# Stack rows reordered, residual rows stored in two halves, first query load on another queue

## The diff under test

In all three stacks the row of depth d and term t moves from 16 t + d to 6 d + t, so each of the six loads writes 16 partitions six apart instead of 16 neighbouring ones; `ek_scratch` is stored in the new order. `e_full` is loaded right after its six stores. `h` is stored in two halves, each when its synthesis is done. The six loads of the first `q2` stack are issued by ScalarE after slice 11 instead of by the sync engine.

```diff
             for t in range(len(K_TERMS)):
-                sp.dma_start(ek_dram[t * HD:(t + 1) * HD, :], ek3[:, K_TERMS[t], :]).then_inc(ext_sent, 16)
-
-            sp.wait_ge(norm_done, ROWS + 1)
-            sp.dma_start(h_dram.rearrange("(t p j) c -> p t j c", t=HALF, j=ROWS), h_sb[:, :, :, :]).then_inc(h_sent, 16)
+                sp.dma_start(ek_dram.rearrange("(d t) x -> t d x", t=len(K_TERMS))[t], ek3[:, K_TERMS[t], :]
+                             ).then_inc(ext_sent, 16)
+            sp.wait_ge(ext_sent, 16 * len(K_TERMS))
+            sp.dma_start(e_full[:, :], ek_dram).then_inc(e_in, 16)
+
+            for t in range(HALF):
+                sp.wait_ge(h_ready, t + 1)
+                sp.dma_start(h_dram.rearrange("(t p j) c -> t p j c", t=HALF, j=ROWS)[t], h_sb[:, t, :, :]).then_inc(h_sent, 16)
...
-            for i in range(STACKED + 1):
+            for i in range(len(slices)):
                 send(i)
-            sp.wait_ge(ext_sent, 16 * len(K_TERMS))
-            sp.dma_start(e_full[:, :], ek_dram).then_inc(e_in, 16)
-            send(STACKED + 1)
-            all_sent(STACKED)
-            for t, n in enumerate(Q_TERMS):
-                sp.dma_start(q2[t * HD:(t + 1) * HD, :, :, :, :].rearrange("d h b q i -> d h (b q i)"),
-                             q_dram[0, n, :, :].rearrange("(h d) x -> d h x", d=HD)).then_inc(stack_in, 16)
-            for i in range(STACKED + 2, len(slices)):
-                send(i)
-            sp.wait_ge(h_sent, 16)
+            sp.wait_ge(h_sent, 16 * HALF)
...
             synthesise(0)
+            dve.engine_nop().then_inc(h_ready, 1)
             normalise(0)
             synthesise(1)
+            dve.engine_nop().then_inc(h_ready, 1)
...
             for i in range(HALF_SLICES, len(slices)):
                 high(i)
+                if i == STACKED + PSLOTS - 1:
+
+                    for j in range(PSLOTS):
+                        act.wait_ge(parts_sent[j], 16 * (STACKED // PSLOTS))
+                    for t, n in enumerate(Q_TERMS):
+                        act.dma_start(q2[t:STACK:len(Q_TERMS), :, :, :, :].rearrange("d h b q i -> d h (b q i)"),
+                                      q_dram[0, n, :, :].rearrange("(h d) x -> d h x", d=HD)).then_inc(stack_in, 16)
...
         def load_q(eng, w, first, end, t):
-            return eng.dma_start(q2[t * HD:(t + 1) * HD, first:end, :, :, :].rearrange("d h b q i -> d h (b q i)"),
+            return eng.dma_start(q2[t:STACK:TERMS, first:end, :, :, :].rearrange("d h b q i -> d h (b q i)"),
...
-                    sp.dma_start(k2[t * HD:(t + 1) * HD, u % KSLOTS, :, :].rearrange("d b k -> d (b k)"),
+                    sp.dma_start(k2[t:STACK:TERMS, u % KSLOTS, :, :].rearrange("d b k -> d (b k)"),
```

More of the change, by code:

```diff
@@ L138, in tokens_stage @@
         h_sent = sem("h_sent")
+        h_ready = sem("h_ready")
         ext_split = sem("ext_split")
```

## The program it belongs to

```python
q, k, v = proj(Wq, bq), proj(Wk, bk), proj(Wv, bv)        # of layernorm(h)
scores = (einsum('bhqd,bhkd->bhqk', q, k) + einsum('bhqd,qkd->bhqk', q, rel_k[idx])) / sqrt(hd)
w = softmax(scores)
out = einsum('bhqk,bhkd->bhqd', w, v) + einsum('bhqk,qkd->bhqd', w, rel_v[idx])
```

## Baseline

| what | value |
|---|---|
| median of three runs | 916.54 us |
| profiled execution's own time | 919.82 us |
| its span | 918.2 us |
| busy share of TensorE (matmul) | 73% |
| busy share of VectorE | 63% |
| busy share of ScalarE | 42% |
| busy share of GpSimd | 34% |
| mean DMA rate over the span | 91 GB/s |

### One profiled run, no edit

One profiled execution on the slowest core, in us unless ns is written; L12 is line 12 of the kernel. 1 busy time (PEld: TensorE's weight loads), 2 busy tenths in 40 slices (PEclk: granted clock), 3 DMA queues, 4 the chain that ended last, 5 costly groups with the idle time before them and its releaser, 6 DMA issues. The chain is left out here.

```text
span 918.2 us, 15537 instructions
## 1 busy us (share of the span) xinstructions
PE 667.9 (73%) x5864; PEld 504.7 (55%) x5864; DVE 574.0 (63%) x922; ACT 389.8 (42%) x607; POOL 315.6 (34%) x328
## 2 busy tenths in 40 slices
PE   0026915987866899688885576089799799999994
PEld 0013414975654689566664465056566566666663
DVE  6886505777766037699911455358668578787781
ACT  0052300644433345255531244056646466666661
POOL 5202403013213410512124504334544445555554
PEclk9999766579888885799999676589989899999999
DMA  9104494115354410422213903800444234231000
GB/s 230 43 0 157 134 135 124 34 30 93 72 80 64 87 31 1 136 73 70 54 42 107 361 5 127 171 25 18 172 164 148 60 141 170 98 106 30 26 21 1
DMA packets 42049, 83.61 MB, mean 91 GB/s; under 512 B 8629, under 2 KB 28687, under 8 KB 39288
## 3 DMA queue, kind: packets, MB, share of 16 engines
q1 hardware_dynamic: 34968, 62.92, 25.3%
q0 software_dynamic: 7008, 19.69, 8.4%
HBM read 64.28 MB, written 19.23 MB: 91 GB/s over the span
## 5 line engine op out<-in xcount | busy, mean ns | idle before, releaser
L1364 PE MATMUL psum<-w1p,xt 128*128 128x512 f32 x552 | 155.7, 419 | 24.1 <-DVE xt L1668 24.1
L1661 DVE TENSOR_TENSOR w1p<-w1s,w1p 128x2048 fp32r<-128x2048 f32 x46 | 129.2, 2810 | 46.3 <-ACT w1p L1465 46.3
L1364 PEld LDWEIGHTS psum<-w1p,xt 128*128 128x128 f32 x552 | 100.8, 196 | 57.0 <-DVE xt L1668 28.2
L919 DVE TENSOR_REDUCE negm<-ps_attn 128x2 bf16<-128x512 f32 x128 | 83.3, 686 | 43.4 <-PE ps_attn L691 42.8
L1243 POOL TENSOR_TENSOR w2p<-w2s,w2p 128x1024 fp32r<-128x1024 f32 x46 | 109.4, 2378 | 0.0
L1465 ACT ACTIVATE w1p<-w1s 128x2048 fp32r (+1 forms) x46 | 88.2, 1920 | 13.6 <-DMA relay<-in_router_b 10.1
L636 POOL COPY q<-mrow 8x1024 bf16<-8x1024 bf16 x32 | 33.2, 1037 | 175.3 <-ACT mrow L842 175.2
L927 DVE TENSOR_TENSOR st<-ps_attn,st 128x512 f32<-128x512 f32 x128 | 81.7, 684 | 6.6 <-PE ps_attn L713 6.5
L689 PE MATMUL ps_attn<-k,q 96*128 96x256 bf16 x256 | 70.8, 305 | 18.0 <-DMA k<-k_scratch 17.0
L1364 PE MATMUL psum<-w2p,ut 128*128 128x256 f32 x552 | 77.0, 289 | 4.3 <-POOL w2p L1243 3.5
L848 ACT ACTIVATE st<-st 128x1024 f32<-128x1024 f32 x64 | 67.8, 1060 | 27.4 <-DVE st L927 27.4
(11 more groups left out here) (213 smaller groups left out, 1141.1 us busy)
## 6 DMA issues: line engine op xcount, KB each, us to landing
w1s<-in_w SPq DMA_DIRECT2D x8, 2048.0 KB, 7.8
k<-k_scratch SPq DMA_DIRECT2D x192, 64.0 KB, 2.3
w2s<-in_w SPq DMA_DIRECT2D x8, 1024.0 KB, 10.7
xb<-xs_scratch POOLq DMA_DIRECT2D x23, 256.5 KB, 3.0
rpv<-in_ext_v POOLq DMA_DIRECT2D x32, 128.0 KB, 2.7
q_scratch<-parts SPq DMA_DIRECT2D x8, 384.0 KB, 4.9
k_scratch<-parts SPq DMA_DIRECT2D x8, 384.0 KB, 5.2
q<-q_scratch SPq DMA_DIRECT2D x6, 512.0 KB, 17.7
```

The costliest lines, as they stand in the source:

```text
L919: dve.tensor_reduce(negm[:, n % 2, 2 * pair:2 * pair + 2], ps[:, pair, :].rearrange("p (b k) -> p b k", b=2), AX.X, ALU.max, negate=True). ...
L1364: pe.matmul(out, x[a][c], w[b][c], start=(start and i == 0 and c == 0), stop=False)
L1661: dve.tensor_tensor(w1p[1][:, half, :, :, :], w1s[:, bass.ds(e % WSLOTS, 1), :, :].rearrange("p o c (a h n) -> p (o c) a h n", a=2, h=HALV ...
```

## Timing with the edit

New time over old: 0.9604, so faster.

The changed kernel takes 881.97 us, the median of four executions (878.14 to 885.74), against 917.64 us for the kernel before, which was run a fourth time beside it (914.18 to 923.65). The ratio is 0.9604, with a 95% interval of 0.9538 to 0.9671. The profiled execution took 885.74 us with a span of 884.1 us, so the two profiles differ by 918.2 - 884.1 = 34.1 us. TensorE's matmuls are busy 667.9 us before and 669.7 us after, so it is the standing still that shrank and not the work that ran faster.

A forecast was written before the change was run, and what follows sets the result against it. The tokens stage was taken as bound by stores on one queue, not by an engine. Terms 8 + 18 + 6 = 32 us gave 916.5 - 32 = 884.5 us; predicted 884 us, range 868 to 899 us.

The forecast's parts named there:

- The store of h: Tokens stage: h leaves in halves during synthesis, so ScalarE's 8.7 us stop behind its 2 MB store goes; 8 us counted.
- The stack load: Tokens stage: slice stores no longer stand behind the first query loads, and spread rows halve the 3 MB load; 18 us.
- The keys: Attention: TensorE waits 17.0 us in all for keys; faster writes into spread rows should remove part, 6 us counted.
- The later stages shift as they are.: After the tokens stage: later stages only start earlier, unchanged in themselves; no separate gain or loss counted.
- The forecast for the other side: Rows six apart slow every write, 32 head loads of keys each stop TensorE about 1 us longer: 940 us; slower 0.03.

## Looking back

### Why the prediction was right

The main cause of the measured gain is the row order, with about half of it: with the stacks' rows put back alone the kernel took 903.85 us instead of about 882.8 us with the whole change, and with the row order as the only change it took 900.82 us instead of 919.96 us. That is 21 and 19 us by the medians (20.1 and 17.6 us by the ratios) of a gain of 36 us; the earlier store of h and the separate queue, without the rows, win 16.3 us. With the rows alone the attention stage started 13.0 us earlier, and most of their remaining gain lies in the first window of attention. The six loads of the first query stack move the same 1,632 packets and 3.15 MB in half the engine time when their 16 partitions lie six apart (0.11 against 0.21 us a packet), so the slowest of them lands 14.3 instead of 25.8 us after its issue, and the stores queued behind or beside them land sooner.

The forecast was 884 us (868 to 899), 32 us of gain made of three terms; 881.97 us was measured, a gain of 36 us.

- **The store of h, forecast 8 us.** The forecast said that ScalarE's 8.7 us stop behind the 2 MB store lies on the path. Right in mechanism: with the store alone put back whole and late, the 8.73 us stop returned and the attention stage started 9.9 us later. By the times that part is worth 13.3 us, give or take 8 us, so the term may be small but is not shown to be.
- **The stack load, forecast 18 us of the 25.8 us stop.** It said that stores of slices would leave the load's shadow, that ScalarE's own issuing would cost about 4.2 us, and that spread rows would halve the load. In the profile after, the issuing is 4.39 us, and 8.2 us of waits for stores remain, together 12.6 us where 7.8 us were left over in the forecast. Still, 18.0 us were won between the projections of the second half and the last value projections, as shorter waits for stores and for TensorE shrank there too and one slice instead of two was left after the last stop; with the 9.0 us before them, the attention stage starts 27.7 us earlier, against 8 + 18 = 26 us in the forecast. With the loads alone back on the sync engine's queue ScalarE stopped 14.90 us, the attention stage started 6.9 us later and the kernel took 893.08 us; with the old rows on ScalarE's queue the stops still summed to 20.9 us and the stage started 13.4 us later. So the queue is the smaller half of this term.
- **The keys, forecast 6 us.** The size was right and the step behind it wrong. The forecast held that keys would land faster because they are written to spread rows themselves. With the key loads alone back in neighbouring rows the first window's stops for keys stayed at 6.4 us (7.6 after, 16.4 before) and the kernel took 883.35 us. What delayed the keys was the other traffic of the first window: GpSimd's loads of the second window's queries, whose rows stayed spread in that run. With all rows put back, which in that window adds only the rows of those query loads, the stops were 15.7 us. The gain is 9.7 us in the first window.
- **"The later stages shift as they are."** Not quite. The second window got 4.3 us longer in the trace. There are 3.3 us of new stops for keys, whose loads take 589 instead of 420 ns to issue, six in a row; with the key loads back in neighbouring rows these issues took 420 ns and the stops fell from 3.9 to 1.5 us. TensorE was also busy 2.2 us longer, at a granted clock of 0.91 instead of 0.94, and over all traces the loss is about 2 us and within the scatter. So the gain of 9.7 us was given back in part, and 5.4 us was the net, near the 6 us by luck.

The forecast for the other side, 940 us from slower writes, had a grain: a key load into spread rows does cost more, but in issuing and not in writing (2.2 us from issue to landing, 2.3 us before). The six loads of a head leave 6 x 0.169 = 1.0 us later, and most of that is hidden, since the next keys are loaded while earlier heads are computed. That this is also the 1 us a head of that forecast is chance.

The Trainium skill, page "SBUF — State Buffer", section "Door 1: The DMA port swizzle", says that a transfer's rate depends on how many of 16 SBUF ports its partitions reach, and gives four ports and 104 GB/s for partitions 0 to 15. Worked out from its map, 16 partitions six apart reach 13 or 14 ports. The trace agrees in direction: 135 GB/s in the slice of the load before, in which stores moved too, and half the time per packet with rows spread. No run here counted ports.

The Trainium skill, page "DMA: Bandwidth & Descriptors", section "Issuing engines are not separate DMA queues", says that loads issued by several engines share the same 16 DMA engines and that a second issuer only saves its sequencer's time. Here a second queue was worth 7 to 12 us. That is no contradiction about bandwidth, since stores and loads did share the engines (94% busy during the load from ScalarE's queue, 92% with it on the sync engine's); it is order that was won, because a slice's store no longer waited its turn behind 3 MB.

### What to carry to other kernels

When a DMA fills few partitions and the DMA engines are busy at a low rate, look at which partitions it writes before looking at the queue: the same bytes into spread rows took half the engine time. That paid for loads of 128 and 512 KB that crowd others; the 64 KB key loads landed no sooner and cost more to issue. A long load ahead of short stores in one queue stops whoever waits for the stores; either shorten the load or give it another queue, and send large results as soon as they exist rather than ahead of the small ones. When a wait names one transfer, test whether another transfer on the same engines is the one that holds it: here the keys were late because of queries.

### What the runs showed of the hardware that was not expected

Issuing a load of 16 partitions in rows six apart took 589 ns of the sync engine's queue, and 420 ns in neighbouring rows, with the same 64 KB; putting only the keys back gave 420 ns again. The six stack loads took 4.83 us to issue from ScalarE with spread rows and 3.49 us with neighbouring ones; by the median of one load that is 721 and 548 ns, and from the sync engine 661 and 539 ns. GpSimd's query loads took 512 ns each in either order.

For the six stack loads the median from issue to landing was 17.7 us before, on the sync engine's queue with neighbouring rows, and 17.0 us with the same rows on ScalarE's queue; with spread rows it was 9.7 us on the sync engine's queue and 10.4 us on ScalarE's. The rows set the length, the queue only who waits.

A load can be late because of another load's rows: with the keys in neighbouring rows both times, TensorE's stops for them in the first window were 15.7 us beside query loads into neighbouring rows and 6.4 us beside query loads into spread ones.
